# Decoder block with mLSTM and mixture of experts: VectorE's late stages in another order, and the tables without a barrier

**Profile.** How to read it: one execution, slowest core, us unless ns; L and a number is a source line. 1 busy time by engine, 2 the same in 40 slices (tenths; PEclk the granted TensorE clock), 3 DMA queues, 4 the chain that set the end, 5 groups by cost and what they waited for, 6 DMA issues and landing times.

```text
span 1094.2 us, 31689 instructions
## 1 busy us (share of the span) xinstructions
PE 901.6 (82%) x11960; PEld 667.2 (61%) x11960; DVE 620.9 (57%) x1318; ACT 473.5 (43%) x794; POOL 508.9 (47%) x654
## 2 busy tenths in 40 slices
PE   4788899888984158879888820999999999999995
PEld 3566666666653125646555520878778787787874
DVE  4767677676643625665655551555555555555553
ACT  3566675765753225543444420333333333333331
POOL 2555565665553304465656572244434344444432
PEclk9999999998987569987988655999999999999998
DMA  8113424334244243343444342233233333332322
GB/s 263 40 41 59 126 71 116 88 79 126 69 117 108 76 124 99 129 122 116 127 139 126 95 131 93 41 50 49 48 51 50 46 52 49 51 50 48 50 34 25
DMA packets 131183, 92.38 MB, mean 84 GB/s; under 512 B 74465, under 2 KB 112097, under 8 KB 130913
## 3 DMA queue, kind: packets, MB, share of 16 engines
q1 hardware_dynamic: 117616, 71.98, 23.9%
q0 software_dynamic: 13296, 17.83, 9.8%
q10 hardware_dynamic: 128, 0.53, 0.2%
HBM read 54.25 MB, written 37.12 MB: 84 GB/s over the span
## 4 chain that ended last, share of the span: by engine, by line
PE 57%; DVE 12%; POOL 8%; ACT 7%; issue 6%; DMA 5%; SPq 2%; POOLq 1%; DVEq 0%; ACTq 0%
PE pair L833 18%; PE pair L846 11%; PE pair L848 6%; POOL sm L1367 4%; PE pair L569 4%; PE pair L583 3%; PE pair L547 3%; POOL xs_scr L1375 2%; PE pair L596 2%; PE pair L804 1%; DMA o_scr<-On 1%; ACT PT L1166 1%; PE pair L727 1%; DVE XB L1039 1%; DVE SD L1020 1%
## 5 line engine op out<-in xcount | busy, mean ns | idle before, releaser
L833 PE MATMUL pair<-XTs,WU 128*128 128x128 bf16 x3408 | 285.0, 220 | 5.2 <-issue 2.8
L833 PEld LDWEIGHTS pair<-XTs,WU 128*128 x3408 | 239.4, 98 | 72.5 <-issue 8.8
L1400 POOL DMA_INDIRECT out_d<-XB x71 | 114.1, 1606 | 240.9 <-DVE XB L1137 226.7
L846 PE MATMUL pair<-WD,Hh 128*128 x568 | 214.8, 379 | 0.0
L1283 ACT ACTIVATE Hf<-pair 128x512 f32<-128x512 f32 x142 | 84.8, 597 | 224.2 <-PE pair L833 224.2
L1128 DVE CAST Hh<-Hf 128x512 bf16<-128x512 f32 x142 | 63.0, 444 | 176.8 <-ACT Hf L1283 175.4
L848 PE MATMUL pair<-WD,Hl 128*128 x568 | 154.8, 273 | 0.0
L1327 POOL TENSOR_SCALAR_AFFINE_SELECT PT<-PT 128x512 f32<-128x512 f32 (+1 forms) x96 | 74.4, 788 | 69.6 <-ACT PT L1166 61.5
L1130 DVE TENSOR_TENSOR Hl<-Hf,Hh 128x512 bf16<-128x512 f32 x142 | 99.8, 703 | 4.9
L1020 DVE TENSOR_TENSOR SD<-pair,SD 128x1024 f32<-128x1024 f32 x48 | 58.7, 1223 | 58.6 <-PE pair L727 26.8
L916 DVE TENSOR_REDUCE mxn<-pair 128x4 f32<-128x1024 f32 x64 | 75.3, 1218 | 27.7 <-PE pair L528 27.6
(11 more groups left out here) (211 smaller groups left out, 1754.8 us busy)
## 6 DMA issues: line engine op xcount, KB each, us to landing
XB<-xs_scr SPq DMA_DIRECT2D x71, 130.0 KB
STG<-wup_in SPq DMA_DIRECT2D x32, 256.0 KB
q_scr<-SPL SPq DMA_DIRECT2D x16, 512.0 KB, 4.0
STG<-wdn_in SPq DMA_DIRECT2D x32, 256.0 KB
o_scr<-On SPq DMA_DIRECT2D x32, 128.0 KB, 4.1
Mm<-o_scr SPq DMA_DIRECT2D x16, 256.0 KB, 2.9
CnT<-ctxt_in SPq DMA_DIRECT2D x16, 256.0 KB, 4.4
WD<-q_scr SPq DMA_DIRECT2D x16, 256.0 KB
```

The lines of the kernel that those rows point to most:

```text
L833: t = e.matmul(upb[r][k][:, 128 * (fm % 4):128 * (fm % 4) + 128], WU[:, bass.ds(reg[j] * 4096 + off, 128)], XTs[:, r, hx, dk, :], start=n ...
L846: e.matmul(yb[r][:, 0:512], Hh[:, r, hsl], WD[:, bass.ds(reg[i] * 4096 + 512 * fk, 512)], start=fk == 0, stop=False, skip_group_check=True)
L1400: e.indirect_dma_start(out=out, out_offset=bass.IndirectOffsetOnAxis(ap=XS[:, i % NX, 256:257].bitcast(I32), axis=0), in_=Yf[:, i % NY, :] ...
```

**Timings so far.**

| what | before |
|---|---|
| median of 3 runs | 1095.47 us (1094.74 to 1095.62) |
| the profiled execution: its time, its span | 1095.94 us, 1094.2 us |
| PE busy | 901.6 us (82%) |
| DVE busy | 620.9 us (57%) |
| POOL busy | 508.9 us (47%) |
| ACT busy | 473.5 us (43%) |
| 560 to 640 us: PE busy | 62.37 of 80 us |
| 560 to 640 us: granted PE clock per 20 us | 0.89, 0.83, 0.81, 0.50 |
| 650 to 665 us: PE, DVE and ACT busy | 0 |

**Reference program.**

```python
x = x + attn(layernorm(x))                   # 16 heads of 16, causal softmax
x = x + mlstm(layernorm(x), ctx, ctx)        # 8 heads of 32
x = x + moe(layernorm(x))                    # 8 experts, the best 2 of each token

# mlstm, per head: q from x, k = v = ctx, gates i and f from [q, k, v]
log_d = lf[t+1] - lf[s+1] + i_pre[s]         # lf: running sum of log_sigmoid(f), s <= t
m     = max_s log_d
s_mat = (q k^T / sqrt(32)) * exp(log_d - m)
h     = s_mat v / (max(|sum_s s_mat|, exp(-m)) + 5e-5)
h     = h * rsqrt(mean(h*h) + 1e-6) * gain

# moe
probs = softmax(x @ router_w + router_b); top_w, top_idx = top_k(probs, 2)
out   = sum over the two experts of top_w * (gelu(x @ up[e].T) @ down[e].T)
```

**Patch.** The list of mLSTM steps is reordered. The transfers of the next batch (B1) are issued after unit 0 instead of at the end of the step, and in two parts, the second one (CX) after B3 of unit 1. The store of x and the layernorm statistics (B4o, B5s) and the routing stage R2 move from unit 0 to unit 1, behind the product of that unit. The last R6 comes one step earlier, and behind it a new kind "tables" in which VectorE makes the tables. The semaphore `end_b`, the drains in front of it and its waits are gone; the engines other than SyncE no longer wait for the scatters (`l_sc`) there, SyncE still does before its first tile load.

```diff
@@ mlstm_steps
                 yield "S", i, u
+            if u == 0 and 1 <= i < B - 1:
+                yield "B1", i + 1, 0
...
                 if ok(i - 2):
                     yield "B4x", i - 2, 0
-                    yield "B4o", i - 2, 0
-                    yield "B5s", i - 2, 0
-                if ok(i - 5) and i % 2 == 0:
+                if ok(i - 5) and i % 2 == 0 and i < B + 4:
                     yield "R6", i - 5, 0
                     ready += 8
-                if ok(i - 4) and i % 2:
-                    yield "R2", i - 4, 0
             if u == 1:
                 if ok(i - 1):
                     yield "B3", i - 1, 0
+                if 1 <= i < B - 1:
+                    yield "B1", i + 1, 1
+                if ok(i - 2):
+                    yield "B4o", i - 2, 0
+                    yield "B5s", i - 2, 0
                 if ok(i - 3):
                     yield "B5", i - 3, 0
                 if ok(i - 4) and i % 2:
+                    yield "R2", i - 4, 0
                     yield "R3", i - 4, 0
...
                     yield "R5", i - 4, 0
+                    if i == B + 3:
+                        yield "R6", i - 4, 0
+                        ready += 8
+                        yield "tables", 0, 0
...
-                if 1 <= i < B - 1:
-                    yield "B1", i + 1, 0
@@ the end of the mLSTM stage, on TensorE, VectorE, ScalarE, GpSimd
-            e.drain().then_inc(end_b, 1)
...
-            for k in range(4):
-                w.wait_ge(l_sc[k], 16 * 16)
@@ vector_mlstm
+                elif kind == "tables":
+                    vector_tables(e, w, link)
...
-            w.wait_ge(end_b, 4)
+            w.wait_ge(t_rb, 1)
@@ sync_mlstm
-            def contexts(b):
+            def contexts(b, part):
                 r = b % 2
+                if part:
+                    w.wait_ge(pvb.sem, pvb.at(b - 2, 2))
+                    e.dma_start(CX[:, r, :, :], ctx_in[b].rearrange("(t p) d -> p t d", p=128)).then_inc(l_cb[r], 16)
+                    return
                 w.wait_ge(s_.sem, s_.at(b - 2, 2))
...
-            w.wait_ge(end_b, 4)
             w.wait_ge(t_ci, 1)
```

More of the change, by code:

```diff
@@ L450, in build @@
         l_sc = [sem(f"l_sc{k}") for k in range(4)]
-        end_b = sem("end_b")
         t_ci, t_rb, l_ze = sem("t_ci"), sem("t_rb"), [sem("l_ze0"), sem("l_ze1")]
@@ L1084, in vector_mlstm, with vector_tables @@
                     e.tensor_copy(SLI[:, (b // 2) % 2], SS).then_inc(sli.sem, 1)
-            e.drain().then_inc(end_b, 1)
-            w.wait_ge(end_b, 4)
[L1088 to L1091, removed]
+            w.wait_ge(t_rb, 1)
+        def vector_tables(e, w, link):
             e.tensor_copy(cni[:, :], CNT).then_inc(t_ci, 1)
@@ L1108, in vector_tables @@
             e.tensor_copy(RBi[:, :], RB[:, :]).then_inc(t_rb, 1)
-            w.wait_ge(t_rb, 1)
-            for k in range(4):
-                w.wait_ge(l_sc[k], 16 * 16)
         def vector_moe(e, w):
@@ L1486, in contexts @@
                                 qsc[b, 32 * j:32 * j + 32, 0:1024]).then_inc(l_q[r], 16)
[L1487 to L1491, removed]
+            for b in range(2):
+                for part in range(2):
+                    contexts(b, part)
             for kind, b, u in bsteps:
@@ L1495, in sync_mlstm @@
                 elif kind == "B1":
-                    contexts(b)
+                    contexts(b, u)
                 elif kind == "B4o":
@@ L1552, in _ @@
                 vector_mlstm(e, w)
-                vector_tables(e, w)
                 vector_moe(e, w)
```

**After the run.** The kernel now needs 3.9% less time.

The kernel after takes 1053.16 us (median of 4 runs, 1050.93 to 1055.95) against 1095.14 us before: a ratio of 0.9611, interval 0.9575 to 0.9647, or 42 us. The profiled executions have spans of 1049.1 and 1094.2 us.

A forecast was written before the change was run, and what follows sets the result against it. In the mLSTM steps nothing was taken as full: TensorE, ScalarE and VectorE form a ring; at the handover a barrier delays the tables. 1095.5 - 17 - 11 = 1067.5 us; predicted 1067 us, 8 times in 10 between 1056 and 1081 us.

The forecast's parts named there:

- 17 us in the mLSTM steps: 16 mLSTM steps: 1.1 us a batch net over 16 batches, early transfers included.
- 11 us at the handover: Handover to the experts: tables and row fills run under the scatters, saving 10 to 11 us, all on the path.
- VectorE's order: mLSTM steps: TensorE waits 2 us a batch for unit 1's product; moving statistics, store and R2 behind it nets 1.1 us.
- the stated way to a slower kernel: Statistics and routing before the third unit lose 1 us a batch, 16 us against 11: 1100.5 us; slower overall: 0.05.
- Early transfers: mLSTM steps: issuing the next batch's transfers ahead of the store adds at most a few tenths a batch, included.
- The first load waits for the last scatter alone: Handover: with tables and fills under the scatters, only the last scatter holds the first tile load, at about 667 us.
- the scatters stay paced by GpSimd: Handover: the scatters are paced by GpSimd's issue and stay as they are; no gain counted.

**Why the prediction was wrong.**

**The forecast.** 1067 us, between 1056 and 1081 us, from 17 us in the mLSTM steps and 11 us at the handover. Measured: 1053.2 us, 42 us below before. The direction and the places were right; the forecast gave the steps too little, 17 us where the 15 mLSTM steps between the first and the last product of unit 0 became 28.8 us shorter.

**The main cause of the outcome.** Three parts, by the medians: the new handover alone 7 us (1095.0 to 1088.1 us); on top of it the statistics, the store and R2 behind unit 1's product 15 us (1072.8 us); on top of that the early transfers 20 us (1053.2 us). The early transfers without the moved stages gave nothing (1088.9 us against 1088.1 us). The largest single number is thus an interaction: moved order and early transfers together are worth 35 us, the one alone 15 us and the other alone nothing. By the ratios and their intervals, the moved stages alone are worth 5 to 19 us, the early transfers on top of them 15 to 30 us, and both together 30 to 39 us.

**VectorE's order, right in kind and somewhat small in size.** The forecast said that TensorE stood about 2 us a batch for unit 1's product, which waited behind statistics and routing in VectorE's queue, and that 1.1 us of it, 17 us in all, would be gained. The wait fell from 24.5 us in 190 us to 3.9 us in 170 us. With the handover new and the transfers late in both kernels, moving these stages shortened the 15 steps from 213.7 to 202.1 us, 0.8 us a step, and all of that is idle time of TensorE (30.0 to 18.0 us). So by itself this term was 12 us in the steps and not 17 us; with the early transfers as well, the idle time fell by 18.4 us, from 34.3 us before to 15.9 us, 1.2 us a step, and that this is close to the 1.1 us that was said is luck, as it is the sum of two changes. That the statistics in front of the third unit would take the gain back, the stated way to a slower kernel, did not happen: TensorE's score matmuls of that unit had no idle time in front of them in the step read, the one of 548 us, in four others of the 12 from 425 to 575 us 0.3 to 0.9 us, and the steps became shorter, not longer.

**Early transfers, the step that failed.** The forecast put them at "at most a few tenths a batch". On top of the moved stages they are worth 19.6 us, 1.3 us a batch. The transfers were judged in the trace before, where they hardly made TensorE wait (1.9 us in 210 us). But they were in time there only because TensorE was late. The change makes TensorE reach the next batch's first scores sooner. With the stages moved and the transfers still queued behind the store of x, the q rows are missing by up to 1.9 us, in 7 waits of 6.6 us together, though they are issued no later within a step than with the old order (5.6 to 6.7 us after unit 0's product begins, in both).

**The granted clock, not in the sum.** The late rows cost 20 us with only 6.6 us of waits, and most of the rest is TensorE working at the lower clock. With late transfers the twelve score matmuls behind a wait took 1.47 us; in a stretch at the upper level they take 0.82 us; and behind two of the waits a whole step ran at a granted clock of 0.69 and took 17.8 and 17.7 us, where the step between them took 12.85 us. Over 15 steps TensorE was busy 184.1 us with late transfers and 166.6 us with early ones for the same matmuls, at granted clocks of 0.838 and 0.911, and over the whole kernel all four runs with late transfers had a lower clock (0.901 to 0.913) than all four with early ones (0.919 to 0.927). The Trainium skill, "TensorE: Matmul & The Clock Gate", section "HAM oscillation — how this bites in real kernels", describes such a case: a wait for a transfer between bursts of matmuls makes the array fall back to half rate, and the next burst starts slow. The trace agrees in kind, with 1.47 against 0.82 us behind a wait; in the case that the Trainium skill describes each wait is longer than the burst of matmuls before it, while the longest wait for the rows here is 1.9 us. Nor is such a wait the only occasion: in the changed kernel 7 of the 36 groups of score matmuls from 425 to 575 us took 1.3 to 1.5 us with no idle time recorded before them, and with early transfers and the stages in their old place, where no wait for q rows is recorded, one whole step ran at 0.70 and took 17.3 us. A test of this cause: with the decay matmuls of unit 0 done twice, late transfers cost 7 us instead of 20 us (1070.2 against 1063.0 us), at clocks over the 15 steps of 0.873 and 0.876. In the kernel before, in contrast, more matmuls in the idle stretches raised the clock from 0.865 to 0.893 and the time did not move (ratio 0.9988, 0.9968 to 1.0008). Perhaps VectorE's order held the steps there whatever the clock; that was not shown.

**The handover, right in the whole and not by itself.** Forecast 10 to 11 us, with the first load about 5 us behind the last scatter. In the changed kernel the first load came 3.7 us behind it instead of 16.0 us, a gain of 12.3 us. With the handover alone changed it was 8.1 us and the kernel gained 7 us, because the row fills took 15.3 us to issue and landed last. "The first load waits for the last scatter alone" held in the changed kernel, not in that one. That the scatters stay paced by GpSimd was right: their cadence is 1.28 us in both traces, and 57 us from the last unit 0 product to the last scatter in both.

**What stays open.** How the 15 us of the moved stages divide between the statistics with the store and R2, and whether the CX part of the transfers matters, was not tried. 4.5 us of the 15 lie in the row fills of the handover (8.1 to 3.6 us) and not in the steps. That late transfers come with a lower clock and 17.5 us more busy time for the same work was measured. That the waits for the rows are what lowers the clock is supported by the repeated matmuls, but these also shortened the waits, so the two were not separated; nor was it found what brings on a whole slow step, which also occurs without such a wait.

**What to carry to other kernels.**

When a change brings an engine sooner to a point, ask again of every input at that point whether it would be there; a transfer that hardly anybody waits for in the trace before may be in time only because its reader is late, and its place in the issuing queue, behind a store that waits for something else, is then the next limit. Where TensorE is nearly full, price a gap in front of it by the matmuls behind it as well: compare the same group's time at both levels of the granted clock, and its busy time for the same work in both traces. Before counting the removal of one barrier as a fixed sum, look at what else must land before the next stage starts.

**What the runs showed of the hardware.**

Four row fills on SyncE's queue, each with a register load from SBUF in front, took 6.6 to 7.3 us beside GpSimd's scatters in the four kernels with the moved stages and 15.3 us in the two with the stages in their old place, with the same instructions in the same order; behind the barrier, with no scatters beside them, they took 5.0 us. In the slow cases the chain of waits shows pieces of 0.7 us one after another. What makes the difference was not found.

In the kernel before, GpSimd's drain behind the last scatter kept the barrier shut until 667.96 us, 6.3 us after that scatter began, where in the changed kernel a plain wait for all scatters let the first load go 3.7 us after the last one began.
